# Four of the thirty pieces of each block's probabilities turned by TensorE instead of the DMA, with a single output accumulator

### What does this kernel compute?

```python
def _L0_xattn_ref(latents, context, Wq, Wk, Wv, Wo):        # latents: layernorm of x (4, 256, 512); context (4, 1601, 512)
    hidden_states = jnp.concatenate([context, latents], axis=1)
    q = (latents @ Wq).reshape(b, q_len, N_KV_HEADS, N_GROUPS, HEAD_DIM)      # 4 key heads x 8 query heads, 128 wide
    k = (hidden_states @ Wk).reshape(b, kv_len, N_KV_HEADS, HEAD_DIM)         # 1857 keys
    v = (hidden_states @ Wv).reshape(b, kv_len, N_KV_HEADS, HEAD_DIM)
    scores = jnp.einsum('bqhgd,bkhd->bhgqk', q, k) * scale
    attn = jax.nn.softmax(scores.astype(jnp.float32), axis=-1).astype(q.dtype)
    out = jnp.einsum('bhgqk,bkhd->bqhgd', attn, v)
    return out.reshape(b, q_len, N_HEADS * HEAD_DIM) @ Wo
x = x + _L0_xattn_ref(_layernorm(x, axis=-1), ctx_4096, Wq, Wk, Wv, Wo)
x = x + _L0_ffn_ref(_layernorm(x, axis=-1), ...)             # a quantized gated feed-forward, 512 -> 256 -> 512
```

### Which lines change?

Pieces 0, 1, 28 and 29 of each block's probabilities (the first two of the high half and the last two of the low half) are turned by TensorE two slots after the block's scores, into one PSUM bank, and copied to SBUF by ScalarE in one instruction. The DMA transpose turns pieces 2 to 27. The bank comes from the output accumulator, which is now single; the scaling out of a block moves into the slot of its values (`OUT_LAG` is gone), and VectorE's reciprocal moves behind its low part.

```diff
--- before.py
+++ after.py
@@ -624,7 +624,8 @@
 TURNS = ALL // ROUND_U
 PCOLS = CHUNKS * P
 VSTEPS = 5
-PV_LAG, OUT_LAG = 4, 5
+PV_LAG, OWN_LAG = 4, 2
+OWN = 2
 P_SCALE = 2.0 ** 14
 
 
@@ -652,7 +653,9 @@
         rk = sb("row_factor", [P, 4], F32)
         sa = stack.enter_context(nc.psum_tensor("scores_a", [P, 2, 1024], F32))
         sb_ = stack.enter_context(nc.psum_tensor("scores_b", [P, 1024], F32))
-        oacc = stack.enter_context(nc.psum_tensor("out_acc", [P, 2, 512], F32))
+        oacc = stack.enter_context(nc.psum_tensor("out_acc", [P, 512], F32))
+        tb = stack.enter_context(nc.psum_tensor("probs_t_psum", [P, 1024], F16))
+        ident = sb("ident16", [P, P], F16)
         BCOLS = KEYS - 1024
 
         pad_zero, ones_made = sem("probs_pad_zeroed"), sem("ones_made")
@@ -662,6 +665,7 @@
         a_done, b_done, min_done, shift_done = (sem(s) for s in ("scores_a_done", "scores_b_done", "min_done", "shift_done"))
         ea_done, eb_done, hi_done, lo_done = (sem(s) for s in ("exp_a_done", "exp_b_done", "hi_done", "lo_done"))
         t_ld = [sem(f"probs_turned{k}") for k in range(4)]
+        id_made, own_done, own_taken = sem("id16_made"), sem("own_turned"), sem("own_taken")
         pv_done, rk_done, o_taken = sem("pv_done"), sem("rk_done"), sem("o_taken")
         o_st, turn = sh.o_st, sem("sp_turn")
 
@@ -715,6 +719,10 @@
             nc.gpsimd.memset(pf[:, :, KEYS:KCOLS], 0.0).then_inc(pad_zero, 1)
             nc.gpsimd.memset(pq[:].rearrange("p s (h n) -> p (s h) n", h=2)[:, :, KCOLS:PCOLS], 0.0).then_inc(pad_zero, 1)
             nc.gpsimd.memset(vhi[:, :, :, D:D + 2], 1.0).then_inc(ones_made, 1)
+            nc.gpsimd.memset(ident[:], 0.0).then_inc(id_made, 1)
+            pool.wait_ge(id_made, 1)
+            nc.gpsimd.affine_select(out=ident[:], in_=ident[:], compare_op=ALU.not_equal, fill=1.0, base=0,
+                                    pattern=[[-1, P]], channel_multiplier=1).then_inc(id_made, 1)
             def slot(t, c):
                 if isinstance(t, int) and t == 0 and c % 4 == 3 and c // 4 < EARLY:
                     early_wo(c // 4)
@@ -750,7 +758,7 @@
 
                 held(lo_done, count(t, c, 1, 1, 1))
                 held(pv_done, count(t, c, 1, 1, -3))
-                sp.dma_start_transpose(pt[:, c % 4], pq[:, c % 4, :]).then_inc(t_ld[c % 4], 16)
+                sp.dma_start_transpose(pt[:, c % 4, OWN:2 * CHUNKS - OWN, :], pq[:, c % 4, OWN * P:2 * PCOLS - OWN * P]).then_inc(t_ld[c % 4], 16)
 
             def load_v(j):
                 sp.dma_start(vraw[:, 0:CHUNKS - 1, :], v_rows[bass.ds(j, 1), 0:CHUNKS - 1, :, :].rearrange("o c p n -> p (o c) n")).then_inc(v_ld, 16)
@@ -799,6 +807,14 @@
                                                 ks[:, head, b, 512 * n:512 * n + cols], start=k == 0, stop=k == 2)
                 return last
 
+            def turn_own(t, c):
+
+                pe.wait_ge(lo_done, count(t, c, 1, 1, 1))
+                wait(pe, own_taken, count(t, c))
+                for n, k in enumerate((*range(OWN), *range(2 * CHUNKS - OWN, 2 * CHUNKS))):
+                    last = nc.tensor.transpose(tb[:, n * P:(n + 1) * P], pq[:, c % 4, k * P:(k + 1) * P], ident[:])
+                last.then_inc(own_done, 1)
+
             def values(t, c):
 
                 head = (c // HEAD) % 2
@@ -807,11 +823,12 @@
 
                     pe.wait_ge(v_lo, count(t, c, VSTEPS, HEAD, VSTEPS))
 
-                wait(pe, o_taken, count(t, c, 1, 1, -1))
+                pe.wait_ge(own_taken, count(t, c, 1, 1, 1))
+                wait(pe, o_taken, count(t, c))
                 for k in range(CHUNKS):
                     n = rows_of(k)
                     for term, (p, rhs, cols) in enumerate(((HI, vhi, D + 1), (HI, vlo, D), (LO, vhi, D + 1))):
-                        last = nc.tensor.matmul(oacc[:, c % 2, 0:cols], pt[0:n, c % 4, p * CHUNKS + k, :], rhs[0:n, head, k, 0:cols],
+                        last = nc.tensor.matmul(oacc[:, 0:cols], pt[0:n, c % 4, p * CHUNKS + k, :], rhs[0:n, head, k, 0:cols],
                                                 start=k == 0 and term == 0, stop=k == CHUNKS - 1 and term == 2)
                 last.then_inc(pv_done, 1)
 
@@ -828,10 +845,13 @@
                     scores(sa[:, c % 2], t, c, (0, 1)).then_inc(a_done, 1)
                     wait(pe, eb_done, count(t, c))
                     scores(sb_, t, c, (2, 3)).then_inc(b_done, 1)
+                if exists(t, c - OWN_LAG):
+                    turn_own(t, c - OWN_LAG)
                 if exists(t, c - PV_LAG):
                     values(t, c - PV_LAG)
 
             pe.wait_ge(ones_made, 1)
+            pe.wait_ge(id_made, 2)
             pe.wait_ge(sh.k_first, 32)
             pe.wait_ge(sh.q_first, 16)
             rounds(pe, slot, PV_LAG)
@@ -857,7 +877,14 @@
                 act.wait_ge(rk_done, count(t, c, 1, 1, 1))
                 if c % UNITS == 0:
                     wait(act, o_st[(c // UNITS) % 2], count(t, c, 16, 2 * UNITS))
-                nc.scalar.activation(ob[:, (c // UNITS) % 2, c % UNITS, :], oacc[:, c % 2, 0:D], ACT.Copy, scale=rk[:, c % 4:c % 4 + 1]).then_inc(o_taken, 1)
+                nc.scalar.activation(ob[:, (c // UNITS) % 2, c % UNITS, :], oacc[:, 0:D], ACT.Copy, scale=rk[:, c % 4:c % 4 + 1]).then_inc(o_taken, 1)
+
+            def take_own(t, c):
+
+                act.wait_ge(own_done, count(t, c, 1, 1, 1))
+                wait(act, pv_done, count(t, c, 1, 1, -3))
+                dst = pt[:, c % 4].rearrange("p (a b) n -> p a (b n)", b=OWN)[:, 0::2 * CHUNKS // OWN - 1, :]
+                nc.scalar.activation(dst, tb[:, 0:2 * OWN * P].rearrange("p (a n) -> p a n", a=2), ACT.Copy).then_inc(own_taken, 1)
 
             def hi_of_values(t, nxt, k):
                 par = nxt % 2
@@ -873,14 +900,16 @@
                     exps(t, c)
                 for nxt, k in v_pieces(t, c):
                     hi_of_values(t, nxt, k)
-                if exists(t, c - OUT_LAG):
-                    take_out(t, c - OUT_LAG)
+                if exists(t, c - PV_LAG):
+                    take_out(t, c - PV_LAG)
+                if exists(t, c - OWN_LAG):
+                    take_own(t, c - OWN_LAG)
                 if exists(t, c):
                     hi_part(t, c)
 
             act.wait_ge(pad_zero, 3)
             act.wait_ge(ones_made, 1)
-            rounds(act, slot, OUT_LAG)
+            rounds(act, slot, PV_LAG)
 
         @block.vector
         def _(dve):
@@ -903,7 +932,7 @@
             def factor(t, c):
 
                 dve.wait_ge(pv_done, count(t, c, 1, 1, 1))
-                nc.vector.reciprocal(rk[:, c % 4:c % 4 + 1], oacc[:, c % 2, D:D + 1]).then_inc(rk_done, 1)
+                nc.vector.reciprocal(rk[:, c % 4:c % 4 + 1], oacc[:, D:D + 1]).then_inc(rk_done, 1)
 
             def scales_of_head(t, nxt):
 
@@ -917,14 +946,14 @@
                                                in1=vhi[:, par, 3 * k:3 * k + 3, 0:D], op0=ALU.mult, op1=ALU.subtract).then_inc(v_lo, 1)
 
             def slot(t, c):
-                if exists(t, c - OUT_LAG):
-                    factor(t, c - OUT_LAG)
                 if exists(t, c):
                     least(t, c, 0)
                     least(t, c, 1)
                     row_shift(t, c)
                 if exists(t, c - 1):
                     lo_part(t, c - 1)
+                if exists(t, c - PV_LAG):
+                    factor(t, c - PV_LAG)
                 for nxt, k in v_pieces(t, c):
                     lo_of_values(t, nxt, k)
                 if c < ROUND_U and c % HEAD == 9 and head_exists(t, c // HEAD + 1):
@@ -934,7 +963,7 @@
             nc.vector.tensor_copy(vcur[:, 0:1], sh.vs[:, 0, 1:2]).then_inc(v_cur, 1)
             dve.wait_ge(v_cur, 1)
             dve.wait_ge(pad_zero, 3)
-            rounds(dve, slot, OUT_LAG)
+            rounds(dve, slot, PV_LAG)
 
 
 FF = 256
```

### What does the profiler show before the change?

How to read it: one execution, slowest core, us unless ns; L and a number is a source line. 1 busy time by engine, 2 the same in 40 slices (tenths; PEclk the granted TensorE clock), 3 DMA queues, 4 the chain that set the end, 5 groups by cost and what they waited for, 6 DMA issues and landing times. The chain is left out here.

```text
span 2383.7 us, 46535 instructions
## 1 busy us (share of the span) xinstructions
PE 2140.4 (90%) x18192; PEld 1863.8 (78%) x18192; DVE 1566.9 (66%) x2084; ACT 1279.4 (54%) x1530; POOL 104.5 (4%) x122
## 2 busy tenths in 40 slices
PE   8999999978899888988888989898898989889995
PEld 6888888867888777877777878787787878867774
DVE  4444433338777767777777787787777878746666
ACT  4333323337666656666666676676666667632221
POOL 1000001113000000000000000000000000020000
PEclk9999999998999989999999999999999999989997
DMA  8565458779999999999999999999999999973320
GB/s 269 172 206 176 137 154 278 245 240 221 227 222 228 228 220 220 217 222 223 222 225 214 224 231 217 217 220 238 215 219 224 220 236 214 210 233 95 88 87 28
DMA packets 1211628, 487.54 MB, mean 205 GB/s; under 512 B 1004292, under 2 KB 1168164, under 8 KB 1211460
## 3 DMA queue, kind: packets, MB, share of 16 engines
q1 hardware_dynamic: 1200932, 447.63, 87.2%
q0 software_dynamic: 10528, 37.37, 4.9%
HBM read 135.18 MB, written 98.08 MB: 98 GB/s over the span
## 5 line engine op out<-in xcount | busy, mean ns | idle before, releaser
L814 PE MATMUL out_acc<-values_hi,probs_t 128*128 128x129 f16 (+1 forms) x7680 | 739.9, 227 | 145.0 <-DMA probs_t<-probs_pair 135.3
L814 PEld LDWEIGHTS out_acc<-values_hi,probs_t 128*128 128x128 f16 (+1 forms) x7680 | 616.6, 100 | 186.7 <-DMA probs_t<-probs_pair 129.2
L814 PE MATMUL out_acc<-values_lo,probs_t 128*128 128x128 f16 (+1 forms) x3840 | 705.2, 224 | 0.0
L900 DVE SCALAR_TENSOR_TENSOR probs_pair<-probs,probs_pair 128x1858 f16<-128x1858 f32 x256 | 534.3, 2087 | 1.8 <-ACT probs_pair L853 1.8
L845 ACT ACTIVATE probs<-scores_b,row_shift 128x833 f32<-128x833 f32 x256 | 244.7, 956 | 492.5 <-DVE row_shift L896 492.5
L798 PE MATMUL scores_a<-keys_area,queries_area 128*128 128x512 f32 x1536 | 429.1, 415 | 34.8 <-issue 27.7
L891 DVE TENSOR_REDUCE piece_mins<-scores_a 128x1 f32<-128x1024 f32 x256 | 312.3, 1220 | 214.9 <-PE scores_a L798 214.9
L853 ACT ACTIVATE probs_pair<-probs 128x1858 f16<-128x1858 f32 x256 | 449.8, 1757 | 5.0 <-DMA probs_t<-probs_pair 4.9
L814 PEld LDWEIGHTS out_acc<-values_lo,probs_t 128*128 128x128 f16 (+1 forms) x3840 | 391.8, 102 | 0.0
L798 PE MATMUL scores_b<-keys_area,queries_area 128*128 128x512 f32 (+1 forms) x1536 | 337.9, 355 | 9.5 <-ACT probs L845 9.5
L798 PEld LDWEIGHTS scores_a<-keys_area,queries_area 128*128 128x128 f32 x1536 | 278.5, 195 | 81.5 <-issue 28.6
(11 more groups left out here) (161 smaller groups left out, 1829.1 us busy)
## 6 DMA issues: line engine op xcount, KB each, us to landing
queries_scratch<-hidden_third SPq DMA_DIRECT2D x64, 512.0 KB, 4.1
queries_area<-queries_scratch SPq DMA_DIRECT2D x64, 512.0 KB, 4.4
keys_area<-keys_scratch SPq DMA_DIRECT2D x32, 929.0 KB, 7.0
keys_scratch<-kv_slots SPq DMA_DIRECT2D x48, 512.0 KB
heads_scratch<-out_rows SPq DMA_DIRECT2D x64, 256.0 KB, 2.8
raw_area<-heads_scratch SPq DMA_DIRECT2D x64, 256.0 KB, 2.8
values_scratch<-kv_slots SPq DMA_DIRECT2D x56, 256.0 KB
values_raw<-values_scratch SPq DMA_DIRECT2D x16, 896.0 KB
```

Source lines behind the costliest of these rows:

```text
L814: last = nc.tensor.matmul(oacc[:, c % 2, 0:cols], pt[0:n, c % 4, p * CHUNKS + k, :], rhs[0:n, head, k, 0:cols], start=k == 0 and term == 0 ...
L900: nc.vector.scalar_tensor_tensor(out=pq[:, c % 4, PCOLS:PCOLS + KCOLS], in0=pf[:, c % 2, :], scalar=P_SCALE, in1=pq[:, c % 4, 0:KCOLS], op ...
```

### How fast was the old version?

| what | value |
|---|---|
| time, median of 3 runs | 2385.51 us (2384.59 to 2387.86) |
| time of the profiled execution | 2385.29 us |
| span of the profiled execution | 2383.7 us |
| mean granted TensorE clock | 0.96 |
| PE busy | 2140.4 us (90%) |
| DVE busy | 1566.9 us (66%) |
| ACT busy | 1279.4 us (54%) |
| share of the 16 DMA engines, hardware queue | 87.2% |

### What did the forecast say?

The DMA transpose was taken as mostly bounding 256 attention blocks of 6.13 us; TensorE's 5.15 + 0.24 = 5.39 us, with issue gap and leftover waits, gave 5.70 us, so 110 us less: 2275 us, 8 in 10 between 2225 and 2350.

### Did it help?

Faster: a run takes 5.0% less time than it did.

The changed kernel takes 2267.01 us (median of 4 runs, 2261.92 to 2271.89), the kernel before in the same runs 2386.69 us: a ratio of 0.9498, 95% interval 0.9472 to 0.9525. The profiled execution took 2263.97 us with a span of 2262.0 us. It is 120 us faster; 2275 us with 110 us less had been forecast. Of the four runs of a later kernel, with two pieces on TensorE, one took 2400.0 us at a mean granted clock of 0.84 where the other three had 0.96, and the time given for it is the median of those three.

The account below looks back on a forecast made before the run.

Parts of the forecast that it names:

- The DMA transpose bounds the blocks.: Attention blocks, 6.13 us each: mostly bound by the DMA transpose, two holding the SyncE queue 9.94 us, 4.97 us each.
- Taking 4 of 30 pieces off the DMA saves 0.66 us a block, by proportion, more than the whole wait.: SyncE queue: if DMA time goes by pieces, 4.97 x 4/30 = 0.66 us a block goes, exceeding TensorE's wait.
- TensorE's four transposes cost 0.24 us a block.: TensorE in each block: four 128-column transposes, starting about 0.06 us apart, add 0.24 us, 5.15 to 5.39 us.
- TensorE alone is then the bound: 5.39 us of work, and 0.31 us for the loop's turn and leftover waits, 5.70 us a block.: TensorE after the change: 5.39 us with the issue gap and leftover waits around key loads, about 5.70 us a block.
- 256 blocks at 6.13 - 5.70 us make 110 us.: All 256 attention blocks: 256 x (6.13 - 5.70) = 110 us less, giving 2275 us.
- The single accumulator and its longer chain fit under the next block's scores.: Between blocks: reciprocal and scaling, about 0.5 us, fit under 3 us of scores, even behind VectorE's 2.1 us low part.
- The feared outcome: New chain makes ScalarE late for the next exponentials: 0.2 us more a block, 2435 us; slower in all 0.08.
- the middle one: DMA transpose time does not fall with its pieces, TensorE's addition hidden in waits: 2385 us; within 0.2% 0.04.

### Why was the prediction right, and the step in it that was not?

The kernel had been forecast at 2275 us, 110 us faster; it took 2267.0 us, 120 us faster (ratio 0.9498, interval 0.9472 to 0.9525). **The main cause: the DMA transposes set the pace of the attention blocks, and the change takes 4 of 30 pieces off them.** With them goes TensorE's waiting for turned probabilities, from 88.7 to 13.9 us in 1000. With only that relief, and the four pieces turned by nobody, the kernel took 2258.6 us, 130 us less than before. With the single accumulator and the new order of steps alone it took 2391.1 us (ratio 1.0011, interval 0.9997 to 1.0024), and with TensorE's transposes and ScalarE's copies added while the DMA still turned all 30 pieces, 2399.0 us (ratio 1.0042, interval 1.0027 to 1.0057).

The steps, one by one:

- *The DMA transpose bounds the blocks.* Right, as the kernel with the relief alone shows. The traces agree: between 600 and 1600 us the period of a block is 1.04 to 1.10 us more than the hold, the median time for which a transpose holds the SyncE queue, in every kernel whose DMA turns 26 or more pieces (holds of 5.14, 5.06, 5.04, 4.83, 4.52 and 4.51 us, periods of 6.23, 6.13, 6.15, 5.92, 5.57 and 5.61 us). With 24 pieces the period came loose from the hold, at 1.23 and 1.50 us above it. The difference holds for these stretches alone: in the last turn of the loop of the kernel before, where no keys are loaded, it was 5.67 - 5.13 = 0.54 us.
- *Taking 4 of 30 pieces off the DMA saves 0.66 us a block, by proportion, more than the whole wait.* Too large. The hold fell from 5.06 to 4.51 us, by 0.55 us, and the kernel with the relief alone gained 130/256 = 0.51 us a block; TensorE, with nothing added to its work, still waited 36.7 us in 1000 for turned pieces. Nor was the saving quite even: with two pieces taken off and given to TensorE the kernel took 2334.5 us, about 50 us less, and the next two pieces gave about 70. Why is open. The Trainium skill (DMA: Bandwidth & Descriptors, Latency and other measured facts, the row on the effective bandwidth of a DMA transpose) gives 261 GB/s for a non-contiguous middle dimension. Thirty pieces of 32,768 bytes in 5.06 us are 194 GB/s, beside loads and stores of keys, queries, values and results, so these transposes ran slower than that.
- *TensorE's four transposes cost 0.24 us a block.* Right as to TensorE: an undisturbed block went from 5.15 to 5.38 us. Of that the time shows about 8 us in all (2267.0 against 2258.6 us, with overlapping intervals), where 256 x 0.24 us would be 61.
- *TensorE alone is then the bound: 5.39 us of work, and 0.31 us for the loop's turn and leftover waits, 5.70 us a block.* This is the step that failed. The work was right (5.38 us). The rest was mis-sized: the period was 5.61 us, so 0.23 us and not 0.31. And TensorE is not the only bound: at 26 pieces the DMA and TensorE are about level. For the DMA this is seen from the relief alone, which ends only 8 us lower; for TensorE from giving it two pieces more, which made the kernel slower, 2280.2 us, with no wait for the DMA left and 98% of the time busy. From those 2280.2 us, less 256 x 0.12 us for the two pieces, TensorE's own limit with four pieces is about 2249 us by my estimate, against 2258.6 us for the DMA's.
- *256 blocks at 6.13 - 5.70 us make 110 us.* That this came within 10 us of the 120 measured is in part luck, as two errors pulled against each other. The gain of a block between 600 and 1600 us was 0.52 us, not 0.43, which over 256 blocks would be 133 us. But the 6.13 us hold in that window alone. Over all 256 transposes the blocks took 6.07 us before and 5.59 us after, 122.5 us less in all: the last turn of the loop, in which no keys are loaded, was already faster before, at 5.67 us, and gained only 0.36 us a block.
- *The sum took no account of the granted clock.* TensorE's busy time a block did not grow at all: 5.43 us before, 5.44 us after, since the mean granted clock rose from 0.95 to 0.99. The relief brings it: with the four pieces turned by nobody the clock was 0.98 and the busy time 5.27 us. An example of a low clock behind a wait:

```profile
980.48 0.29 PE L814 MATMUL out_acc<-values_hi,probs_t 128*128 128x129 f16 x1 [2.44 <-DMA probs_t<-probs_pair]
980.56 0.31 PE L814 MATMUL out_acc<-values_lo,probs_t 128*128 128x128 f16 x1
...
984.00 0.28 PE L814 MATMUL out_acc<-values_hi,probs_t 128*128 128x129 f16 x2
984.12 0.22 PE L814 MATMUL out_acc<-values_lo,probs_t 128*128 128x128 f16 x1
```

  This is the timeline of the kernel before. TensorE worked at a granted clock of 1.00 and then waited 2.44 us. Behind the wait the clock was 0.50 (980.4 to 982 us), TensorE's lower level of 1.2 GHz, and a matmul on the values' low half takes 0.31 us; later in the same block, at 1.00 (2.4 GHz), it takes 0.22 us. With two pieces on TensorE, where the wait was still 46.7 us in 1000, the clock was 0.96 and the busy time 5.50 us. So the higher clock paid for the transposes: 5.38 us of work at the old clock would keep TensorE busy for 5.38/0.95 = 5.66 us, more than the whole period of 5.61 us (an estimate from the means).
- *The single accumulator and its longer chain fit under the next block's scores.* Right: alone they changed nothing beyond the interval, and in the changed kernel TensorE waited 1.5 us in all for ScalarE to scale a result out. The chain of the changed kernel at 904.9 us shows the room:

```profile
904.92 0.22 PE L831 MATMUL out_acc<-values_hi,probs_t 65*128 65x129 f16 x1
...
905.52 0.16 DVE L935 RECIPROCAL row_factor<-out_acc 128x1 f32<-128x1 f32 x1
905.71 0.37 ACT L880 ACTIVATE out_rows<-out_acc,row_factor 128x128 f32<-128x128 f32 x1
905.98 0.59 ACT L887 ACTIVATE probs_t<-probs_t_psum 128x512 f16<-128x512 f16 x1
```

  The accumulator's last matmul starts at 904.92 us, it is read out by 906.1 us, and the next block's values start at 907.80 us: 1.7 us to spare.

The feared outcome, 2435 us with ScalarE late for the next exponentials, did not come: ScalarE's work grew by the 592 ns of the copy, and it still waited 157.2 us in 1000 for VectorE's row shifts (321.3 before). Nor did the middle one, 2385 us with a DMA transpose whose time does not fall with its pieces: the hold fell by 0.55 us.

### What carries over to other kernels?

Where a DMA transpose sets the pace and TensorE waits for it, hand TensorE pieces until the two are level: the work hides in the waits, and the wait that goes also lifts the clock. Look for the level from both sides, TensorE's waits for the DMA (here 46.7, 13.9 and 0 us in 1000 with 28, 26 and 24 pieces on the DMA) and the DMA queue's waits for its input (36.6, 55.8 and 101.7 us): the times were 2334.5, 2267.0 and 2280.2 us. Size what a transposing DMA saves from how long it holds its queue at several sizes, and not by the share of pieces alone. And before a window's rate is multiplied by the number of blocks, see whether the blocks outside it run at the same rate.

### What did the runs show of the hardware that was not expected?

- Four consecutive 128x128 f16 transposes on TensorE add 0.24 us though each shows 0.22 us; they overlap like the 128-column matmuls around them, which start about 0.06 us apart at a granted clock of 1.00.
- The hold of a DMA transpose on the SyncE queue was 5.06, 4.83, 4.51 and 4.16 us for 30, 28, 26 and 24 pieces: 0.23, 0.32 and 0.35 us for two pieces each, where 2/30 of 5.06 is 0.34. The 4.16 us are those of the kernel with six pieces on TensorE; with nothing on TensorE 24 pieces had 4.22 us.
- At a turn of the loop of 32 blocks TensorE stands still and then runs slow. In the changed kernel for example:

```profile
1068.31 2.41 PE L806 MATMUL scores_a<-keys_area,queries_area 128*128 128x512 f32 x6 [4.44 <-issue]
1070.52 2.14 PE L806 MATMUL scores_b<-keys_area,queries_area 128*128 128x512 f32 x6
```

  After 4.44 us in which nothing shown held it, the scores took 2.41 and 2.14 us, where 1.63 and 1.31 us are usual. The granted clock had been 1.00 from 1061 to 1068 us and was 0.62 from 1068 to 1072 us. The Trainium skill (Runtime: NRT & Kernel Launch, Instruction fetch mechanics) says that a taken branch to a page outside the current window forces a fetch before execution goes on. The place, the loop's turn, agrees; that the 4.44 us are this fetch no run here shows.
